# Two attention blocks and their seam: first maxima in an added iteration, key copies and stack loads in halves

### What is the reference?

```python
x = _layernorm(x + _L0_attn_ref(x, ...))
# inside _L0_xattn_ref(x, ctx):
q = shape(query_states @ wq, T); k = shape(key_value_states @ wk, S); v = shape(key_value_states @ wv, S)
scores = jnp.einsum('bhtd,bhsd->bhts', q, k) + bias
weights = jax.nn.softmax(scores, axis=-1)
attn = jnp.einsum('bhts,bhsd->bhtd', weights, v)
```

### What was edited?

- The first eight maximum chunks of sequence 0 leave the end of the self-attention block. The loop of the cross-attention starts at iteration -2 and does them there. In iteration -1 the values of sequence 0 are projected in tiles 1 to 3 and no longer in 8, 10 and 11.
- The keys of context 1 are projected one stage later and split by VectorE and no longer by GpSimd.
- The contexts 0 and 1 and the weights are loaded once, into tiles that both blocks share. The third context is loaded in iteration -2.
- The query stores of groups 2 and 3 are issued at the start of the cross-attention block. The rows of ones in the spare stack buffer are copied by DMA from another one, where GpSimd wrote the whole buffer.
- ScalarE makes the second key copy in the following tile, between its two exponentials.
- The stack loads of a key part wait for the store of that part alone.
- GpSimd masks the products (x_own) ahead of the reciprocals; VectorE multiplies by the reciprocals afterwards.

The core of the diff:

```diff
+def store_q(sp, m, g):
+    for i in range(3):
+        for a in range(2):
+            half = m.qparts[i, g * GB:(g + 1) * GB, DH * a:DH * (a + 1), :]
+            sp.dma_start(half..., m.qpart[...]...).then_inc(m.s_qd[g], 16)
...
-        K_AT, K_BANK = {1: 0, 4: 1}, (6, 2)
+        K_AT, K_BANK = {1: 0, 5: 1}, (6, 2)
...
-            first_k(0)
+            store_k(0)
+            sp.wait_ge(s_kw, 48)
+            sp.wait_ge(s_kz, 1)
+            stack_k(sp, d, m, 0, m.s_kl[0])
             for g in range(1, NG):
                 clear_q(g)
-            store_q(0)
+            sp.dma_start(m.ctxt[:, 1, :], d["ctxT"][C:2 * C, :]).then_inc(m.s_ctx[1], 16)
+            sp.dma_start(m.wv[:, :], d["wv"]).then_inc(m.s_w, 16)
+            for i in range(2):
+                sp.dma_start(m.sel[:, i, :], d["sel"][i]).then_inc(m.s_w, 16)
+            store_k(1)
+            sp.wait_ge(s_q3, 1)
+            sp.wait_ge(s_qz[0], 16)
+            store_q(sp, m, 0)
+            sp.wait_ge(s_kw, 96)
+            sp.wait_ge(s_mem, 3)
+            stack_k(sp, d, m, 1, m.s_kl[1])
             sp.wait_ge(m.s_qd[0], 16 * 6)
-            stack_q(sp, d, m, 0, 0, m.s_ql[0])
-            first_k(1)
-            stack_q(sp, d, m, 1, 1, m.s_ql[1])
-            for g in range(1, NG):
-                store_q(g)
+            for n in range(SA_K):
+                stack_q(sp, d, m, n, n, m.s_ql[n])
+            sp.wait_ge(s_q3, 2)
+            sp.wait_ge(s_qz[1], 16)
+            store_q(sp, m, 1)
+            for g in range(2, NG):
+                sp.wait_ge(s_qz[g], 16)
...
-            for n in range(HEAD_START):
-                if n >= 2:
-                    pe.wait_ge(m.s_mr, n - 1)
-                max_scores(nc, m, ps[:, 4 + n % 2, :], 0, n // PAIRS, n % PAIRS).then_inc(m.s_mx, 1)
...
+                    if g == NG - 1:
+                        dve.wait_ge(s_kf, 6)
+                        nc.vector.tensor_tensor(kpart[:, 1, :], k_left, kpart[:, 0, :], ALU.subtract).then_inc(s_kr, 1)
...
-        FIRST = -1
+        FIRST = -2
-        HEAD_MISC = {4: ("k", 0, 3), 5: ("k", 1, 3), 7: ("k", 2, 3), NMT: ("nmt", 0, 1),
-                     8: ("v", 0, 1), 10: ("v", 1, 1), 11: ("v", 2, 1)}
+        HEAD_MISC = {1: ("v", 0, 1), 2: ("v", 1, 1), 3: ("v", 2, 1), NMT: ("nmt", 0, 1),
+                     4: ("k", 0, 3), 5: ("k", 1, 3), 7: ("k", 2, 3)}
...
                     if j == XH and live(g, u - 1):
                         dve.wait_ge(s_ro, b)
-                        nc.vector.tensor_tensor(x_own[:, :], x_sb[:, :], rec[:, :], ALU.mult).then_inc(s_xo, 1)
+                        dve.wait_ge(s_rc, 2 * b)
+                        nc.vector.tensor_tensor(rec[:, :], x_own[:, :], rec[:, :], ALU.mult).then_inc(s_xo, 1)
...
+            def rest_of_k(g, u, j):
+                user = misc_user(g, u, j)
+                if user and user[0] == "k":
+                    cols = slice(user[1] * CH, (user[1] + 1) * CH)
+                    nc.scalar.copy(k_left[:, cols], misc[:, 0:CH]).then_inc(s_kf, 1)
...
                             nc.scalar.activation(e_sb[0:K, j % E_RING, h * HALF:(h + 1) * HALF],
                                                  st_ps[0:K, w % ST_BANKS, 0:HALF], ACT.Exp).then_inc(s_ex, 1)
+                            if h == 0:
+                                rest_of_k(g, u, j - 1)
+                    else:
+                        rest_of_k(g, u, j - 1)
...
                             nc.scalar.copy(kpart[:, 0, cols], misc[:, 0:CH])
-                            nc.scalar.copy(k_left[:, cols], misc[:, 0:CH]).then_inc(s_kf, 1)
...
-            for g in range(NG):
-                pool.wait_ge(m.s_qd[g], 16 * 6)
-            for h in range(2):
-                ins = nc.gpsimd.memset(m.kst[:, SA_K, h * PAIRS // 2:(h + 1) * PAIRS // 2, :].bitcast(F32), TWO_ONES)
-                ins.then_inc(s_kz, 1)
...
                 if live(g, u - 1):
-                    pool.wait_ge(s_rc, 2 * b)
-                    nc.gpsimd.tensor_tensor(rec[:, :].rearrange("p (i t) -> p i t", t=T),
-                                            rec[:, :].rearrange("p (i t) -> p i t", t=T),
+                    pool.wait_ge(s_xr, b)
+                    wait(pool, s_xo, b - 1)
+                    nc.gpsimd.tensor_tensor(x_own[:, :].rearrange("p (i t) -> p i t", t=T),
+                                            x_sb[:, :].rearrange("p (i t) -> p i t", t=T),
...
-                    for i in range(3):
-                        sp.wait_ge(s_kw[i], 16 * (u + 3 - SA_K))
-                    stack_k(sp, d, m, u + 2, m.s_kl[(u + 2) % RING])
+                    for part in range(3):
+                        sp.wait_ge(s_kw[part], 16 * (u + 3 - SA_K))
+                        stack_k(sp, d, m, u + 2, m.s_kl[(u + 2) % RING], part)
...
-            sp.dma_start(wk[:, :], d["wk"]).then_inc(s_w, 16)
-            load_ctx(2, 2)
-            load_ctx(0, 0)
-            sp.dma_start(wv[:, :], d["wv"]).then_inc(s_w, 16)
-            for i in range(2):
-                sp.dma_start(sel[:, i, :], d["sel"][i]).then_inc(s_w, 16)
-            load_ctx(1, 1)
-            for g in range(NG):
-                sp.wait_ge(m.s_qd[g], 16 * 6)
             sp.dma_start(m.wo[:, :, :], d["wo"]).then_inc(m.s_wo, 16)
             sp.dma_start(own[:, :], d["own"]).then_inc(s_own, 16)
+            for g in range(2, NG):
+                store_q(sp, m, g)
+            for g in range(1, NG):
+                sp.wait_ge(m.s_qd[g], 16 * 6)
+            for rows in (slice(SLOTS, STEP * (LANES - 1), STEP), slice(M_ROW, AUG)):
+                sp.dma_start(m.kst[rows, SPARE, :, :], m.kst[rows, 0, :, :]).then_inc(s_kz, 16)
             run(iteration)(sp)
```

More of the change, by code:

```diff
@@ L52 @@
 SA_K = 2
+SPARE = 2
 Q_LOAD = 16 * SLOTS
@@ L78, in stack_rows, with stack_k @@
     return slice(STEP * first + slot, STEP * (first + lanes - 1) + slot + 1, STEP)
-def stack_k(sp, d, m, u, signal):
+def stack_k(sp, d, m, u, signal, part=None):
     r = u % RING
     for slot, i in enumerate(KPART):
+        if part is not None and i != part:
+            continue
         sp.dma_start(m.kst[stack_rows(slot), r, :, :],
@@ L94, in stack_q @@
                      m.qparts[i, bass.ds(n, 1), :, :].rearrange("n l c -> (n l) c")).then_inc(signal, 16)
+def store_q(sp, m, g):
+    for i in range(3):
+        for a in range(2):
+            half = m.qparts[i, g * GB:(g + 1) * GB, DH * a:DH * (a + 1), :]
+            sp.dma_start(half.rearrange("n l (p c) -> (l p) n c", c=TT)[:, :, a * T:(a + 1) * T],
+                         m.qpart[a * C // 2:(a + 1) * C // 2, i, g * GT:(g + 1) * GT].rearrange(
+                             "c (n t) -> c n t", t=T)).then_inc(m.s_qd[g], 16)
 def max_scores(nc, m, dst, r, c, p):
@@ L137, in self_attention_block @@
         sd, rstd = sb("sd", [TT, NG, NTG]), sb("rstd", [TT, NG, NTG])
-        scratch = m.kst[:, SA_K, :, :].rearrange("k p s -> k (p s)")
-        qpart = scratch[:, 0:3 * TOK].rearrange("k (i n) -> k i n", i=3)
+        scratch = m.kst[:, SPARE, :, :].rearrange("k p s -> k (p s)")
+        qpart = m.qpart
         kpart = scratch[:, 3 * TOK:3 * (TOK + S)].rearrange("k (i s) -> k i s", i=3)
@@ L142, in self_attention_block @@
         rel, onehot, u_sb = sb("rel", [32, H]), sb("onehot", [32, URANGE]), sb("u_sb", [H, URANGE])
-        flat = m.vals[:, :, :, :].rearrange("p a b c -> p (a b c)")
-        ctxt, k_left = [flat[:, i * S:(i + 1) * S] for i in range(2)], flat[:, 2 * S:3 * S]
-        wk = sb("wk0", [C, C])
+        k_left = m.ctxt[:, RING - 1, :]
         ps = ctx.enter_context(nc.psum_tensor("sa_ps", [P, 8, 512], F32))
@@ L156, in self_attention_block @@
         s_qz = [sem(f"qz{g}") for g in range(NG)]
-        s_cx = [sem(f"cx{n}") for n in range(SA_K)]
         s_wk, s_kp, s_kf, s_kr, s_kw = (sem(n) for n in ("wk", "kp", "kf", "kr", "kw"))
         block = ctx.enter_context(nc.Block())
-        K_AT, K_BANK = {1: 0, 4: 1}, (6, 2)
+        K_AT, K_BANK = {1: 0, 5: 1}, (6, 2)
         NEAR_AT = {7: 0, 8: 1}
@@ L207, in _, with store_k @@
                 sp.dma_start(m.near_nat[a * T:(a + 1) * T, :, 0:NEAR], src[:, :, 0:NEAR]).then_inc(s_un, 16)
-            def first_k(n):
+            def store_k(n):
                 sp.wait_ge(s_kr, 3 * n + 3)
@@ L212, in first_k @@
                     sp.dma_start(m.kparts[n, i, :, :], kpart[:, i, :]).then_inc(s_kw, 16)
[L213 to L219, removed]
-                for i in range(3):
[L221 to L225, removed]
-            first_k(0)
+            store_k(0)
+            sp.wait_ge(s_kw, 48)
+            sp.wait_ge(s_kz, 1)
+            stack_k(sp, d, m, 0, m.s_kl[0])
             for g in range(1, NG):
                 clear_q(g)
-            store_q(0)
-            sp.wait_ge(m.s_qd[0], 16 * 6)
-            stack_q(sp, d, m, 0, 0, m.s_ql[0])
-            first_k(1)
-            stack_q(sp, d, m, 1, 1, m.s_ql[1])
-            for g in range(1, NG):
-                store_q(g)
```

(77 more changed lines are left out.)

1 line of the change is left out of this document (removed).

### What did one profiled run look like?

The page is one execution under the profiler, slowest core; times in us unless marked ns, Lnnn a source line. Parts: engine busy times, 40 slices in busy tenths (PEclk is TensorE's granted clock), DMA queues, the critical chain, the costliest instruction groups (busy, mean ns, idle before and its releaser), DMA issues. The chain is left out here.

```text
span 1071.3 us, 26028 instructions
## 1 busy us (share of the span) xinstructions
PE 947.7 (88%) x10410; PEld 656.3 (61%) x10410; DVE 735.4 (69%) x1702; ACT 613.2 (57%) x1423; POOL 387.1 (36%) x323
## 2 busy tenths in 40 slices
PE   6864579999989999899999999999999987799996
PEld 3652256666666666666666666667766665555564
DVE  5655558887878888778888888888878873530014
ACT  2311157766767776666777776776767756352232
POOL 5530524554444455545444445555444400000000
PEclk9856689999999999999999999999999989899998
DMA  7608665566566665555566766655666500300001
GB/s 221 207 13 165 118 194 180 167 180 182 167 194 179 200 187 191 181 167 170 190 183 180 209 182 197 184 167 180 182 197 192 162 12 2 111 1 0 1 9 26
DMA packets 56720, 156.13 MB, mean 146 GB/s; under 512 B 23264, under 2 KB 35480, under 8 KB 53528
## 3 DMA queue, kind: packets, MB, share of 16 engines
q1 hardware_dynamic: 56072, 152.84, 49.0%
q10 hardware_dynamic: 528, 1.63, 0.5%
HBM read 111.63 MB, written 42.63 MB: 144 GB/s over the span
## 5 line engine op out<-in xcount | busy, mean ns | idle before, releaser
L794 ACT ACTIVATE e_sb<-st_ps 128x448 f32<-128x448 f32 (+1 forms) x768 | 372.9, 555 | 88.5 <-DVE st_ps L724 59.6
L110 DVE TENSOR_REDUCE cmax<-max_ps 112x1 f32<-112x512 f32 x512 | 334.2, 681 | 110.3 <-PE max_ps L100 110.1
L100 PE MATMUL max_ps<-kst,qst 111*112 111x512 bf16 x760 | 269.1, 396 | 34.1 <-DMA qst<-qslots 19.9
L615 PEld LDWEIGHTS st_ps<-qst,kst 114*128 114x128 bf16 (+1 forms) x3072 | 198.6, 102 | 123.0 <-ACT e_sb L794 54.1
L615 PE MATMUL st_ps<-qst,kst 114*128 114x112 bf16 (+1 forms) x3072 | 233.7, 215 | 33.7 <-ACT e_sb L794 27.6
L107 DVE CUSTOM_DVE_ANT_0 near_out<-max_ps,near_nat 112x476 bf16<-112x476 f32 x248 | 150.6, 650 | 36.2 <-PE max_ps L100 36.0
L854 POOL TENSOR_TENSOR rec<-rec,own 128x280 f32<-128x280 f32 x32 | 21.0, 655 | 406.1 <-DVE rec L750 406.1
L645 PE MATMUL pv_ps<-e_sb,vals 128*32 128x168 f32 (+1 forms) x3072 | 151.7, 315 | 0.0
L100 PEld LDWEIGHTS max_ps<-kst,qst 111*112 111x112 bf16 x760 | 85.1, 132 | 77.0 <-issue 36.3
L841 POOL TENSOR_TENSOR kpart<-k_left,kpart 128x500 bf16<-128x500 f32 x90 | 122.3, 1358 | 23.9 <-ACT k_left L812 21.7
L811 ACT CAST kpart<-misc 128x500 bf16<-128x500 f32 x90 | 51.8, 575 | 111.1 <-PE misc L691 111.1
(11 more groups left out here) (128 smaller groups left out, 930.0 us busy)
## 6 DMA issues: line engine op xcount, KB each, us to landing
kst<-kparts SPq DMA_DIRECT2D x192, 375.0 KB, 6.3
kparts<-kpart SPq DMA_DIRECT2D x90, 375.0 KB, 2.7
ctxt<-in_ctxT SPq DMA_DIRECT2D x32, 750.0 KB, 7.4
qst<-qslots SPq DMA_DIRECT2D x192, 28.0 KB, 6.4
qslots<-qst SPq DMA_DIRECT2D x4, 672.0 KB, 10.2
kparts<-kst SPq DMA_DIRECT2D x6, 375.0 KB, 3.4
h<-in_h SPq DMA_DIRECT2D x2, 1024.0 KB, 8.8
vals<-in_ctxT ACTq DMA_DIRECT2D x2, 750.0 KB, 9.4
```

The costliest lines, as they stand in the source:

```text
L100: return nc.tensor.matmul(dst[0:TT, 0:hi - lo], m.qst[0:M_ROW, r, p, :], m.kst[0:M_ROW, r, p, lo:hi], start=True, stop=True)
L110: return nc.vector.tensor_reduce(m.cmax[:, r, c, p:p + 1], src[0:TT, 0:BOUND[c + 1] - BOUND[c]], AX.X, ALU.max)
L615: mm = nc.tensor.matmul(st_ps[0:K, w % ST_BANKS, p * TT:(p + 1) * TT], m.kst[0:AUG, u % RING, 4 * h + p, j * P:j * P + K], m.qst[0:AUG, u ...
L794: nc.scalar.activation(e_sb[0:K, j % E_RING, h * HALF:(h + 1) * HALF], st_ps[0:K, w % ST_BANKS, 0:HALF], ACT.Exp).then_inc(s_ex, 1)
```

### How fast was the old version?

| | us |
|---|---|
| runs before | 1064.58, 1070.59, 1072.39 (median 1070.59) |
| profiled execution, its own time | 1073.1 |
| its span | 1071.3 |
| TensorE busy | 947.7 (88%) |
| VectorE busy | 735.4 (69%) |
| ScalarE busy | 613.2 (57%) |
| GpSimd busy | 387.1 (36%) |

### Did it help?

Faster: a run takes 5.5% less time than it did.

| | before | after |
|---|---|---|
| median, us | 1067.88 (4 runs) | 1008.23 (4 runs, 1006.64 to 1014.00) |
| ratio, 95% interval | | 0.9449 (0.9392 to 0.9505) |
| profiled execution, its own time / span, us | 1073.1 / 1071.3 | 1014.0 / 1012.2 |
| TensorE busy, us (share of span) | 947.7 (88%) | 937.9 (93%) |
| first to last transposed score (the loop), us | 142.2 to 905.2 | 124.8 to 843.5 |

The change made the kernel faster by 5.5%. The two spans differ by 59.1 us. The loop gave 44.3 us of it (763.0 to 718.7), the seam in front of it 17.4 us (it begins at 124.8 in place of 142.2 us), and the part behind the loop gave back 2.6 us (166.1 to 168.7).

What follows compares the result with a forecast made beforehand. The prediction took TensorE as the bound, busy 186.64 of 200 us, with 39.1 us of waits to win. 1070.6 - 14 (queries) - 7 (key copies) - 3 (seam) = 1046.6, put at 1050 us for new VectorE waits, range 1033 to 1066.

Steps and rivals of the forecast that it cites:

- The key copies: In the loop, second key copy behind the next half exponential: a third of TensorE's 22.4 us wait for exponentials, 7 us.
- The query loads: In the loop, earlier splits and stacking by part take 14 us off the 16.7 us wait for stacked queries.
- The seam: Ahead of the loop, third context's key products start the same again; taking values out of the tiles behind gives 3 us.
- The second keys: Key split on VectorE costs about what the freed port gives back; no term in the sum.
- The allowance: Some freed time turns into waits for VectorE, so 1050 us in place of the summed 1046.6.

### Why was the prediction wrong?

The time was forecast at 1050 us, 1033 to 1066, and came out at 1008.23 us, where the kernel before took 1067.88. The direction was right; two terms were far too small, each for a wrong reason, and a third came out for one of its two reasons alone. The main cause of the measured outcome is that TensorE hardly waits in the loop any more: its idle time there fell from 49.7 to 13.7 us, and with the three edits of the loop alone (the second key copy a tile later, stack loads by part, products masked ahead of the reciprocals) the kernel took 1025.6 us against 1065.47 us, some 40 of the 60 us.

**The key copies.** The prediction gave the shifted second key copy a third of TensorE's wait for exponentials, 7 us of 22.4, and left two thirds to the tiles with near bias, values and denominators. This step failed. With both copies put back in a row the loop grew by 25.8 us, the wait rose from 3.0 to 36.6 us, and the kernel took 1035.41 us. Before the change 25.7 of the 27.6 us of this wait in the whole loop lay in tiles 7 and 9, two tiles behind the key products of tiles 5 and 7 with their two copies; the prediction shared the wait out among the tiles by what ScalarE does there, where one iteration of the timeline shows in which tiles TensorE stands. The prediction also added the two waits of the loop up. They hid each other: in each of the 15 iterations with key products where TensorE waited for queries, its wait for exponentials in tile 9 shrank from 0.6 us to 0.2 or nothing. Undone one at a time, the copies, the masking and the stacking cost 25.8, 12.7 and 1.0 us of loop time, 39.5 of the 44.3 us that the loop gained; the rest is not assigned.

**The query loads.** The prediction took 14 us from the wait of 16.7 us for stacked queries, by earlier splits and by stacking part by part. The amount was about right: over the whole loop the wait went from 19.9 to 1.6 us. Of the two means the first does nearly all of it. With the reciprocals masked again the loop grew by 12.7 us and the wait was back at 14.5 us; with all stack loads behind all three parts the loop grew by 1.0 us and the wait was 3.9 us. A likely reason, which no run isolates: the stores of the last two parts are issued back to back anyway, so there is little for the earlier loads to gain. What the prediction left out is that three of the four longest of these waits came with half clock, as the section on the hardware shows.

**The seam.** The prediction gave it 3 us, since the third context would be loaded as late as before and its keys start at the same time. This step failed too: the loop began 17.4 us earlier. The keys of that context started 9.6 us earlier, 5.0 us of it ahead of the first query store. That part is uncertain: the first query store came at 74.6 and 71.2 us in two traces of kernels whose first block issues its stores and loads in the old order, and at 64.9 to 69.6 us in five with the new order. The other 4.6 us lie behind that store. From it to the first key product of the third context it took 47.3 and 46.7 us in the two traces and 41.8 to 42.7 us in the five; before, that product last waited (4.20 us) for tables that the second block loaded behind two contexts in the DMA queue, and after the change they are loaded earlier. No run takes these 9.6 us apart. A further 7.8 us came behind that point, where the prediction counted only the work of the moved values. With the values alone put back the kernel took 1017.71 us, and the stretch from first key to first score went from 12.4 to 20.8 us: the values had held a context load, and behind it in the same queue waited the first row maxima, which every score of the first sequence needs. The maxima lay ready for 4.2 us before their DMA was issued.

**The second keys.** The prediction held that splitting the keys of context 1 on VectorE costs about what it frees there. It costs 5.2 us (three subtractions of 1.72 us), and ahead of it the normalisation of the first group fell from 7.49 to 1.11 us, with GpSimd idle beside it. Putting the stage and the split back on GpSimd made the kernel slower, 1015.47 us, but that run also made TensorE wait 11.22 us for a context, so the split's own worth stays open.

**The allowance.** The 3.4 us that the forecast held back for new waits on VectorE were mostly not needed: TensorE's waits for VectorE rose from 2.5 to 4.4 us in all between 120 and 910 us, and in mid-loop TensorE is busy for 197.28 of 200 us. The part behind the loop gave back 2.6 us.

### What carries over to other kernels?

When an engine near its limit waits in a loop, find the tile in which it stands in one iteration of the timeline before sharing the wait out; two copies in a row on the engine that feeds it can make nearly all of it. Two waits that follow each other can hide one another, so that their gains do not add up. In a queue that issues in program order, look for what stands in front of the one small transfer that everything waits for, and move what that in turn waits for. To shorten a chain of transfers, start its first link earlier; splitting a later link paid 1.0 us here, where its last inputs arrive together.

### What did the runs show of the hardware?

Half clock often came with short waits of TensorE, but not always. In the kernel before, TensorE paused 1.82 us for a query load in an otherwise busy stretch, and soon after the granted clock was 0.53 of full speed for 3.6 us, that is mostly at 1.2 GHz of the two levels 1.2 and 2.4. The pause in the timeline, and the stretch by busy time, with its neighbours:

```profile
258.45 0.61 PE L100 MATMUL max_ps<-kst,qst 111*112 111x476 bf16 x2 [1.82 <-DMA qst<-qslots]
```

```profile
147.20:259.70 112.50, 104.69 (x1375) 74.89 (x1377) 90.64 (x206) 78.65 (x191) 51.38 (x45) 1.00 0.63 185
259.70:263.30 3.60, 3.60 (x39) 2.46 (x39) 2.02 (x7) 2.08 (x5) 3.44 (x4) 0.53 0.06 22
263.30:454.30 191.00, 177.92 (x2351) 128.17 (x2350) 157.45 (x361) 133.28 (x323) 88.47 (x78) 1.00 0.62 186
454.30:457.90 3.60, 3.60 (x43) 2.40 (x41) 1.99 (x7) 1.10 (x3) 3.44 (x4) 0.53 0.03 9
```

The same followed a pause of 2.28 us (at 454.3 us) and came within one of 3.24 us (at 860.4 us, 7.0 us long). But a pause of 2.30 us that ended at 309.1 us was followed by full clock, as the third line shows, and so were the twelve shorter query waits, of up to 1.5 us. With the reciprocals masked again the one pause of 3.2 us again came with 6.8 us of half clock. So the length of a pause alone does not tell which one costs clock.

After the change the clock stood at full speed from 130 to 825 us. With the slow stretches at its two ends the loop held 22.8 us of half clock before and 4.0 us after. If matmuls take twice the time at half clock, half of the difference, 9.4 us, is what the clock gave back. That is an estimate; measured, the same matmuls took 8.3 us less of busy time.

GpSimd holds up some of VectorE's work. Four normalisations of 112 x 128 elements took 7.49 us beside GpSimd's subtraction and memset in the kernel before, 3.95 us beside one subtraction with the second keys put back on GpSimd, and 1.11 us with GpSimd idle. Four batch-norm statistics just ahead of them were not held: 0.88 us beside a subtraction, 0.87 us with GpSimd idle. GpSimd's subtraction took 3.02 us in both traces, so here it was VectorE that lost. The rows of the kernel before:

```profile
55.10 7.49 DVE L481 TENSOR_SCALAR x<-x,mv,rstd 112x128 f32<-112x128 f32 x4
55.18 3.02 POOL L252 TENSOR_TENSOR kst<-vals,kst 128x1500 bf16<-128x1500 f32 x1
58.26 3.94 POOL L264 MEMSET vals<- 128x4608 f32 x1
```

The Trainium skill, on the page "SBUF — State Buffer", section "SBUF: two separate sides", says that the two engines share one pair of ports, and that of a GpSimd instruction and a VectorE instruction of a kind that uses the pair, the first to start holds it for its whole duration while the other stands. The trace agrees in that the four instructions end at 62.59 us, behind both of GpSimd's. On who starts first it does not: by its records the first normalisation began at 55.10 us, 0.08 us ahead of GpSimd's subtraction, and was still the one that was held.
